# Reordering the preparation of a graph attention kernel: query products before turnings, a fifth home for value rows, exponentials between evictions

**Trace summary.** One profiled execution on the slowest core, in us unless ns is written; L12 is line 12 of the kernel. 1 busy time (PEld: TensorE's weight loads), 2 busy tenths in 40 slices (PEclk: granted clock), 3 DMA queues, 4 the chain that ended last, 5 costly groups with the idle time before them and its releaser, 6 DMA issues.

```text
span 2087.5 us, 29195 instructions
## 1 busy us (share of the span) xinstructions
PE 2044.2 (98%) x11217; PEld 1112.9 (53%) x11217; DVE 1451.8 (70%) x2125; ACT 861.8 (41%) x1070; POOL 139.8 (7%) x104
## 2 busy tenths in 40 slices
PE   8798999999999999999999999999999999999999
PEld 4344444444444444444444444444444478888888
DVE  5785567877787788778877887778785764444443
ACT  4775345455445545544554455445543420000000
POOL 0241000000000000000000000000000101111110
PEclk9999999999999999999999999999999999999999
DMA  8966647656645664565466546654666445555541
GB/s 258 311 222 179 189 106 167 181 140 170 189 131 148 167 183 136 149 169 174 136 156 172 165 136 166 170 156 136 166 168 176 135 101 122 122 134 132 134 121 41
DMA packets 561842, 329.44 MB, mean 158 GB/s; under 512 B 489344, under 2 KB 489344, under 8 KB 557696
## 3 DMA queue, kind: packets, MB, share of 16 engines
q1 hardware_dynamic: 561792, 328.79, 58.4%
HBM read 139.99 MB, written 67.11 MB: 99 GB/s over the span
## 4 chain that ended last, share of the span: by engine, by line
PE 93%; DVE 2%; ACT 2%; DMA 2%; issue 1%; SPq 0%; POOL 0%; ACTq 0%; DVEq 0%
PE ps L857 32%; PE ps L868 31%; PE ps L944 19%; PE ps L921 4%; PE ps L848 3%; PE ps L787 2%; PE ps L707 1%; DMA work_region<-in_L_gnn_value_dram 1%; PE ps L714 1%; ACT work_region L1006 1%; PE ps L814 1%; DVE work_region L1301 0%; DVE stats L1278 0%; DMA work_region<-value_region 0%; ACT value_region L1023 0%
## 5 line engine op out<-in xcount | busy, mean ns | idle before, releaser
L868 PE MATMUL ps<-key_region,work_region 128*128 128x512 f16 x3072 | 670.5, 379 | 2.2 <-DVE work_region L1494 2.2
L857 PE MATMUL ps<-value_region,work_region 128*128 128x512 f16 x3072 | 668.1, 379 | 2.6 <-DMA work_region<-work_region 2.6
L857 PEld LDWEIGHTS ps<-value_region,work_region 128*128 128x128 f16 x3072 | 300.5, 98 | 365.3 <-issue 3.0
L868 PEld LDWEIGHTS ps<-key_region,work_region 128*128 128x128 f16 x3072 | 300.5, 98 | 364.5 <-issue 2.6
L1494 DVE SCALAR_TENSOR_TENSOR work_region<-ps,r_s,work_region 128x512 f32<-128x512 f32 x256 | 190.2, 749 | 153.8 <-PE ps L868 142.8
L1125 ACT ACTIVATE work_region<-work_region 128x1024 f32<-128x1024 f32 x128 | 134.8, 1053 | 349.4 <-DVE work_region L1461 349.4
L1666 DVE SCALAR_TENSOR_TENSOR work_region<-ps,sc,work_region 128x256 f32<-128x256 f32 (+3 forms) x112 | 84.0, 750 | 225.2 <-PE ps L944 225.2
L1467 DVE TENSOR_TENSOR work_region<-work_region 128x1024 f16<-128x1024 f32 x128 | 156.2, 1222 | 77.9 <-ACT work_region L1143 77.9
L944 PE MATMUL ps<-key_region,work_region 128*128 128x256 f16 x1792 | 198.2, 273 | 0.0
L944 PEld LDWEIGHTS ps<-key_region,work_region 128*128 128x128 bf16 x1792 | 175.3, 98 | 20.3
L1131 ACT ACTIVATE work_region<-work_region,nbias,sc 128x1024 f32<-128x1024 f32 x128 | 158.4, 1238 | 51.0 <-DVE nbias L1487 51.0
(11 more groups left out here) (159 smaller groups left out, 1445.2 us busy)
## 6 DMA issues: line engine op xcount, KB each, us to landing
work_region<-in_adj_dram SPq DMA_DIRECT2D x32, 2048.0 KB, 8.5
adj_scr<-work_region SPq DMA_DIRECT2D x128, 256.0 KB, 2.5
work_region<-in_L_gnn_value_dram SPq DMA_DIRECT2D x11, 1024.0 KB, 7.7
work_region<-in_x_dram SPq DMA_DIRECT2D x8, 1024.0 KB, 7.9
value_region<-in_L_gnn_key_dram SPq DMA_DIRECT2D x8, 1024.0 KB, 9.4
q_scr<-work_region SPq DMA_DIRECT2D x8, 1024.0 KB, 5.4
work_region<-q_scr SPq DMA_DIRECT2D x32, 256.0 KB, 8.0
work_region<-in_x_dram SPq DMA_DIRECT2D x32, 256.0 KB, 3.9
```

The source lines that it names most:

```text
L857: last = pe.matmul(bank(6 + b), pT[m][:, lh * (SC // P) + k, :], VV[:, (SC // P) * m + k, rh, :], start=(m == 0 and k == 0 and i == 0), st ...
L868: last = pe.matmul(bank(n % 4), qT[s[1]][:, lh, a, :], KT[:, rh, a, n * D:(n + 1) * D], start=(i == 0), stop=(i == 3 * DB - 1))
```

**Starting point.**

| what | value |
|---|---|
| median of 3 runs | 2085.33 us (2084.99 to 2088.69) |
| profiled execution, its time and its span | 2089.28 us, 2087.5 us |
| PE, DVE, ACT, POOL busy over the span | 2044.2, 1451.8, 861.8, 139.8 us |
| granted TensorE clock, mean | 0.993 |

**Computes.**

```python
# N = 4096 rows, D = 512; adj is 4096 x 4096, x, key, value are 4096 x 512, all float32
h = maximum(layernorm(x), 0)
q = h @ Wq.T + bq;  k = key @ Wk.T + bk;  v = value @ Wv.T + bv
scores = (q @ k.T) / sqrt(4096) * adj
scores = where(abs(scores) < 1e-5, -1e9, scores)
x = x + (softmax(scores) @ v) @ Wm.T + bm
h = maximum(layernorm(x), 0)
x = x + adj @ (h @ weight) + bias
```

**Modification.**

- In the query stage TensorE makes the query products of group k before it turns x of group k + 2, not after. ScalarE takes the upper parts of a turned group one iteration later, and its value bounds after the third and fourth query eviction of an iteration. The sharing of the largest size of the value weight moves from group 2 to group 3, and the two VectorE steps ahead of it move one step back.
- Value group 1 is loaded into a fifth home, the part of the value region that held key rows 4 to 7, once these are turned; group 2 can then be loaded right behind it. Loads of later groups stand ahead of turnings in SyncE's queue, the first two adjacency stores stand behind the turning of group 2, and group 5 is split in step 0 rather than in step 1.
- The four exponentials of tile 0 stand between the evictions of value tiles in the chunk of index 4 of step 1, not behind them and the cast of a part of adj.

```diff
--- before.py
+++ after.py
@@ -144,7 +144,7 @@
         w2hl = view(R, 56, 8, F16).rearrange("p (a h d) -> p a h d", a=DB, h=2)
 
 
-        value_homes = [rows32(r, kb) for r, kb in ((R, 48), (R, 24), (VR, 48), (VR, 56))]
+        value_homes = [rows32(r, kb) for r, kb in ((R, 48), (R, 24), (VR, 48), (VR, 56), (VR, 8))]
         value_split = [rows16(r, kb) for r, kb in
                        ((R, 0), (R, 16), (R, 32), (R, 32), (R, 32), (VR, 40), (R, 32), (R, 32))]
         value_T = [turned16(R, kb) for kb in (40, 48)]
@@ -246,7 +246,7 @@
         q_stored = [sem(f"q_stored{b}") for b in range(2)]
         keyT_made, key_hi, key_lo = [sem(n) for n in ("keyT_made", "key_hi", "key_lo")]
 
-        value_loaded = [sem(f"value_loaded{b}") for b in range(4)]
+        value_loaded = [sem(f"value_loaded{b}") for b in range(5)]
         value_turned = [sem(f"value_turned{b}") for b in range(2)]
         split_hi, split_lo, value_product, value_hi, value_lo = [sem(n) for n in (
             "split_hi", "split_lo", "value_product", "value_hi", "value_lo")]
@@ -311,9 +311,9 @@
             return range(EARLY + 3 * n, EARLY + 3 * n + 3) if n < 6 else ()
 
 
-        SPLIT_AFTER = {(0, 1): 1, (0, 2): 2, (0, 4): 3, (0, 6): 4, (1, 0): 5, (1, 1): 6, (1, 2): 7}
+        SPLIT_AFTER = {(0, 1): 1, (0, 2): 2, (0, 4): 3, (0, 6): 4, (0, 7): 5, (1, 1): 6, (1, 2): 7}
         EVICT_IN = {3: (0, 1), 4: (2, 3), 5: (4,), 6: (5, 6), 7: (7,)}
-        HOME = (0, 1, 1, 1, 2, 3, 2, 3)
+        HOME = (0, 4, 1, 1, 2, 3, 2, 3)
         TURNED_TO = (1, 0, 1, 0, 1, 0, 1, 0)
 
         def home_loads(g):
@@ -445,6 +445,10 @@
             def load_query(t):
                 sp.dma_start(qT[t % 2], q_scr[t].rearrange("p (h a n) -> p h a n", h=2, a=DB)).then_inc(q_in[t % 2], 16)
 
+            def home_free(g):
+                sp.wait_ge(split_hi, g + 1)
+                sp.wait_ge(split_lo, g + 1)
+
             def turn_values(g):
                 sp.wait_ge(split_hi, g + 1)
                 sp.wait_ge(split_lo, g + 1)
@@ -464,19 +468,21 @@
                 load_query(t)
             turn_values(0)
             sp.wait_ge(q_product, DB * NG)
+            sp.wait_ge(keyT_made, 2 * GT)
             load_values(1)
+            load_values(2)
             store_queries(NG - 1)
             sp.wait_ge(r_made, NG)
             sp.wait_ge(hT_made, (NG - DMA_TURNED) * GT)
             sp.wait_ge(value_turned[TURNED_TO[0]], 16)
             sp.dma_start(tt[0], adj[rows(0), :]).then_inc(adj_in[0], 16)
             turn_values(1)
-            load_values(2)
+            home_free(2)
+            load_values(3)
+            sp.wait_ge(value_product, GT)
+            turn_values(2)
             keep_adj(0, 0)
             keep_adj(0, 1)
-            sp.wait_ge(value_product, GT)
-            turn_values(2)
-            load_values(3)
             keep_adj(0, 2)
             sp.wait_ge(value_product, 2 * GT)
             turn_values(3)
@@ -487,13 +493,15 @@
             keep_adj(0, 3)
             sp.wait_ge(keyT_made, NT)
             load_values(5)
+            home_free(4)
+            load_values(6)
             sp.wait_ge(value_product, 3 * GT)
             turn_values(4)
-            load_values(6)
+            home_free(5)
+            load_values(7)
             keep_adj(1, 0)
             sp.wait_ge(value_product, 4 * GT)
             turn_values(5)
-            load_values(7)
             keep_adj(1, 1)
             sp.wait_ge(value_product, 5 * GT)
             turn_values(6)
@@ -759,7 +767,7 @@
 
             pe.wait_ge(weight_evacuated, item[0])
 
-            SHARED_AT = {2: (2, 4, 5), NG - 2: (3, 2, 4)}
+            SHARED_AT = {3: (2, 4, 5), NG - 2: (3, 2, 4)}
 
             def query_products(k):
                 if k < DMA_TURNED:
@@ -799,9 +807,9 @@
                         last = pe.transpose(bank(s)[:, a * P:(a + 1) * P], xg[k % 2][:, s, a * P:(a + 1) * P], ident32[:])
                     last.then_inc(hT_made, 1)
             for k in range(NG - 1):
+                query_products(k)
                 if k >= 2 and k + 2 < NG:
                     turn_x(k + 2)
-                query_products(k)
 
 
             def turn_key(t):
@@ -1067,13 +1075,9 @@
                 act.copy(qst[k % 2][:, :, 0, o, :], q32[:, o % 2, :].rearrange("p (s n) -> p s n", s=GT)).then_inc(q_hi, 1)
 
             for k in range(NG - 1):
-                if DMA_TURNED <= k + 2 < NG:
-                    upper_h(k + 2)
-                if k + 2 < NG:
-                    bound_values(k + 2)
+                if DMA_TURNED <= k + 1 < NG:
+                    upper_h(k + 1)
                 query(k, 0)
-                if k + 2 < NG:
-                    bound_root(k + 2)
                 if k + 3 < NG:
                     root(group(k + 3))
                 query(k, 1)
@@ -1082,7 +1086,11 @@
                 if k + 3 < DMA_TURNED:
                     upper_rows(k + 3)
                 query(k, 2)
+                if k + 2 < NG:
+                    bound_values(k + 2)
                 query(k, 3)
+                if k + 2 < NG:
+                    bound_root(k + 2)
                 if k == 3:
                     act.wait_ge(w2_scaled, 1)
                     act.activation(w2hl[:, :, 0, :], w232, ACT.Copy, scale=col(G_W2)).then_inc(weight_hi, 1)
@@ -1163,16 +1171,19 @@
                             cast_adj((0, i), m)
                 elif s and isinstance(idx(s), int) and idx(s) == 1:
                     for n in range(CH):
-                        upper_values(late_values(n))
+                        if n == HC:
+                            for m, v in enumerate(late_values(n)):
+                                upper_values((v,))
+                                exponentials(0, tt[0], m)
+                            exponentials(0, tt[0], HC - 1)
+                        else:
+                            upper_values(late_values(n))
                         for i, m in CHECK_IN.get((1, n), ()):
                             cast_adj((0, i), m)
                         if (1, n) in SPLIT_AFTER:
                             split_upper(SPLIT_AFTER[1, n])
                         if n < HC:
                             magnitudes(0, tt[0], n)
-                        if n == 4:
-                            for m in range(HC):
-                                exponentials(0, tt[0], m)
                         if n == 5:
                             upper_parts(0, tt[0], 0)
                             upper_parts(0, tt[0], 1)
@@ -1370,21 +1381,21 @@
             def query_step(k):
                 row_terms(group(k - 1))
                 layernorm(group(k))
+                norm_scales(group(k))
+                if k == 5:
+                    spread_maxima(4, 5, 2)
+                if k > DMA_TURNED:
+                    lower_h(group(k - 1))
                 if k == 5:
                     copy_maxima(4, 5, 2)
                     powers_below(wch, 4, 5, G_W2)
                     dve.tensor_copy(fl[:, 7:8], fl[:, 4:5]).then_inc(w2_scaled, 1)
-                if k > DMA_TURNED:
-                    lower_h(group(k - 1))
-                norm_scales(group(k))
                 scans(k - 3)
                 if k < DMA_TURNED:
                     lower_rows(k)
             for k in range(3, NG):
                 query_step(k)
                 if k == 4:
-                    spread_maxima(4, 5, 2)
-                if k == 3:
                     dve.wait_ge(weight_evacuated, 15)
                     dve.wait_ge(wvm_in, 48)
                     wch.mark(dve.tensor_tensor(b2_b[:], b2_b[:], bm_b, ALU.add))
```

**Estimate beforehand.** TensorE was taken to bound the kernel nearly everywhere, so time saved in the first 330 us would last. Gains of 8.5 + 7 + 2 = 17.5 us took 2085.3 us to 2068 us, range 2059 to 2078.

**Effect.** The edit cost 0.93% of the run time.

The changed kernel is slower: 2109.52 us median (2105.55 to 2110.88), ratio to the kernel before 1.0093, 95% interval 1.0074 to 1.0113, about 19.5 us. The kernel before, timed beside it in six executions, had a median of 2089.82 us (2084.99 to 2094.33), so the ratio is taken from that figure and not from the 2085.33 us of its first three. The forecast was 2068 us, faster.

The account below looks back on a forecast made before the run.

Parts of the forecast that it names:

- TensorE's 7.79 and 3.19 us of waits for normalised x will be covered by products.: Query products: another group's products cover both TensorE waits; with 1.5 us, 12.5 us in all, of which 8.5 us counted.
- Two VectorE steps move out of the chain.: Query products: two VectorE steps leave the chain, a help within the 8.5 us gain, with no size of its own.
- Value bounds no longer stand ahead of query evictions: Query products: ScalarE's value bounds, which wait for a transfer, stop preceding query evictions; within the 8.5 us, no own size.
- A new wait of some us should show, for normalise stands between query evictions.: Query products: a new wait of some us, so only 8.5 of 12.5 us is counted as gain.
- The 5.28 us for the load go, about 3.9 us of the 9.13 us wait remain.: Values: an earlier load takes 5.28 us off TensorE's key-eviction wait, leaving about 3.9 us; part of a 7 us gain.
- The low clock mostly gone: Values: TensorE's low clock (4.04 us for products that take 2.75) mostly goes; part of a 7 us gain.
- Group 5 earlier, 1.76 us gone; 0.5 us off the last wait.: Phase C: earlier split and turning remove 1.76 us; the 2.58 us wait before the first context product shrinks 0.5; 2 us gain.
- The way to the other side that was named: Stores behind a 5 us turning and normalise holding query evictions: new 9 us waits each, about 2087 us; slower given 0.02.

**Why the prediction was wrong.**

The main cause of the slowdown is a loop between ScalarE and VectorE that the new order closes in the query stage. VectorE works in program order and now takes the lower parts of a turned group behind the scales of the next group's norm; the list of changes leaves this move out, but it is in the diff (`norm_scales` ahead of `lower_h`). The lower parts need ScalarE's upper parts, which stand one iteration later, behind the normalising of that next group, which needs those scales. (With the upper parts that late, the lower parts could not have stayed ahead of the scales: each engine would then wait for the other for ever.) The next root of ScalarE in turn needs statistics that stand behind the lower parts. So each engine does its share while the other waits: in one round of the changed kernel's trace 11.4 and 10.2 us, 21.6 us from one root to the next, where the same round took 16.4 us before; the round ahead of it took 25.1 us instead of 14.6.

The number that shows it: in the changed order, with the exchange of the weight's largest size left out, moving only VectorE's lower parts one step later took the kernel from 2103.86 to 2088.50 us; putting the old order back instead gave 2084.77 us.

The Trainium skill, in "Trainium Architecture — The Big Picture", section "Inside one NeuronCore", says that each engine has an instruction stream of its own and that the engines meet only through semaphores. The trace agrees: while VectorE waited 10.59 us at the head of its stream for an upper part, a scan, row terms and statistics of 7.0 us (2.19 + 2.45 + 2.38) stood in its stream behind that wait.

Point by point. "Key turning" below is where the query stage ends, at 156.39 us before and 177.18 us in the changed kernel.

- "TensorE's 7.79 and 3.19 us of waits for normalised x will be covered by products." Those waits went, and 7.94 and 9.88 us came at two other places, both ahead of an exchange of largest sizes over partitions. The step that failed is the one behind it: that covering a wait of TensorE shortens a stage in which VectorE and ScalarE are about four fifths busy. The stage is a chain through those two, and TensorE only joined it elsewhere. Predicted 8.5 us less, measured 20.8 us more. Even with the exchange left out and the lower parts moved later, which removes all of the loop but one wait of 5.9 us, no gain showed: key turning began at 159.22 us in the new order and at 153.81 us in the old. There the traces show TensorE waiting 9.64 us ahead of the last exchange in the new order and 3.36 us in the old, since the last turning of x now stands right ahead of it; that this is the reason for the difference was not tested by a run of its own.
- "Two VectorE steps move out of the chain." They moved one group back, and the exchange that they feed moved from group 2 to group 3. TensorE's part of it waits for the last query eviction of group 2, which ScalarE now does behind normalising and bounds; VectorE waited 7.93 and 4.35 us for the two halves. Without this exchange the changed kernel fell from 1.0093 to 1.0066 of the kernel before, 5.6 us with overlapping intervals, and key turning began 2.2 us earlier; in the old order, with late bounds, it fell from 1.0049 to 0.9977, 15 us, and key turning began 14.5 us earlier. The costs of order and exchange overlap: without both the kernel is 24 us faster than changed, not 18.6 us (the order, with the exchange left out) + 15 us (the exchange, in the old order), since one wait hides behind the other. Where the exchange was left out of the new order, VectorE's 7.93 us wait for it became one of 8.69 us for the upper parts.
- "Value bounds no longer stand ahead of query evictions" was counted as a help. (A value bound is ScalarE's pass over value rows, from which a bound on their largest size is made.) In the old order, late bounds and no exchange together gave 0.9977 of the kernel before, where early bounds and the exchange in group 2 gave 0.998: late bounds are not the main cost, but a small one could be hidden in this pair. In the new order a bound sits in ScalarE's half of the loop (2.00 us of the 21.6); early bounds took 2.7 us off, within the noise, and made VectorE's longest wait 8.60 us instead of 10.58.
- "A new wait of some us should show, for normalise stands between query evictions." Such waits did show, 12.8 us in ten pieces in the changed kernel between 60 and 180 us, where it was 3.7 us in two before. But they were followed only for TensorE; nobody's turn was followed round through two iterations of ScalarE and VectorE.
- "The 5.28 us for the load go, about 3.9 us of the 9.13 us wait remain." Right: ScalarE's split no longer waits for the load, and 3.75 us remained. "The low clock mostly gone" was wrong: the products behind the shorter wait took 4.45 us and the score chunk behind the 2.16 us wait another 4.44 us, where 4.04 and 2.75 us stood before. From the start of key turning to the start of that score chunk it took 55.61 us where it took 60.58 before, 5.0 us less; the chunk itself gave 1.7 us back. So this part gained 3.3 us, not 7.
- "Group 5 earlier, 1.76 us gone; 0.5 us off the last wait." The last wait fell from 2.58 to 2.24 us, nearly as said. The 1.76 us went too, but TensorE, now earlier, waited 2.42 us for the turning of group 4, with 1.3 and 0.4 us of low clock behind it. That turning landed 8.8 us after its issue, beside a load that now stands ahead of it, where it took 6.7 us before. From the end of the slow score chunk on, this part lost 2.0 us and did not gain 2. In all the value stage gave 1.3 us in the changed kernel's trace, where 9 us were expected. In six other kernels with the same value stage it gave 1.3 to 6.3 us, and the 5.0 us between the extremes are low clock (about 4.5 us) and a shorter wait for that turning (0.5 us): the term for the clock was the one mis-sized.
- The way to the other side that was named, the adjacency stores behind a turning, cost TensorE no such wait: between the score chunk at 232.79 us and 277 us it never stood. Holding of query evictions by normalise was part of what did happen, though the worst case was put at the time before and given little chance.

**What to carry to other kernels.**

Where two engines with fixed orders feed each other, write down for one iteration what stands ahead of each wait on either side, and follow it once round: if A's result for the next group stands behind its wait for B, and B's behind its wait for A, the stage takes the sum of both shares and not the longer. Moving one instruction kind a step later, behind work that the other engine waits for, can close such a loop. A wait of the busiest engine that goes away can be worth nothing as long as the chain through the others is as long as it was. And the price of an exchange between three engines must be taken in the order in which it will stand: at the start of key turning the same one cost 2.2 us in one order here and 14.5 us in another.

**What was not expected of the hardware.**

A shorter wait did not mean less low clock. Behind 9.13 us of waiting TensorE's granted clock was 0.64 from 209 to 215 us and 1.00 from 215 to 222 us (kernel before). Behind 3.75 us it was 0.59 from 224.4 to 230.7 us and still 0.74 from 230.7 to 237.2 us (changed kernel), so that the same score chunk took 4.44 us instead of 2.75 us. Seven kernels have this wait at 3.74 or 3.75 us, with 2.16 us more ahead of the chunk; the chunk took 4.44 us in five of them and 2.75 us in the other two (the new order without the exchange, with the lower parts as changed and with the lower parts moved later). The same instructions behind the same wait thus ran in part at the lower of the two levels, 1.2 and 2.4 GHz, or wholly at the higher. A term for the clock behind such a wait is therefore best given as a range, here 0 to 1.7 us for this chunk alone. The Trainium skill, in "TensorE: Matmul & The Clock Gate", section "What's actually happening", says that how many matmuls run slowly varies from run to run of one kernel; the runs here show it between kernels with the same order at that place.

The fastest and the slowest execution of the kernel with the query stage put back lay 9.7 us apart (2078.44 to 2088.18 us), more than any of the value stage's terms. Traces read that stage more closely, but one trace is not enough for it either: from key turning to the first context product it took 161.02 to 166.01 us in the seven kernels that share the stage, against 167.27 us in the one trace of the kernel before.
